# Weight staging in its own room and new instruction orders in an eight-core group-norm and convolution kernel

**Profiler page.** How to read it: one execution, slowest core, us unless ns; L and a number is a source line. 1 busy time by engine, 2 the same in 40 slices (tenths; PEclk the granted TensorE clock), 3 DMA queues, 4 the chain that set the end, 5 groups by cost and what they waited for, 6 DMA issues and landing times.

```text
span 388.5 us, 5953 instructions; the slowest of 8 cores (382.0 to 388.5 us)
## 1 busy us (share of the span) xinstructions
PE 348.0 (90%) x2192; PEld 340.8 (88%) x2192; DVE 269.1 (69%) x704; ACT 209.6 (54%) x290; POOL 136.0 (35%) x226
## 2 busy tenths in 40 slices
PE   0087955899999999999999999999999998999895
PEld 0087954899999999899999998999999997999895
DVE  2597978927666788996685779875857778832454
ACT  1525959547126664794147646972196648510353
POOL 0057880025970044476000146391000005994000
PEclk9999885779999999999999999999999999999999
DMA  7960035050000035026000233224000402020035
GB/s 172 319 221 3 0 110 166 1 168 0 2 0 2 0 137 196 0 84 224 26 3 0 80 119 133 86 84 165 2 0 1 168 2 83 0 84 0 2 126 205
DMA packets 8668, 30.81 MB, mean 79 GB/s; under 512 B 832, under 2 KB 2240, under 8 KB 8128
## 3 DMA queue, kind: packets, MB, share of 16 engines
q1 hardware_dynamic: 8640, 30.44, 22.6%
HBM read 17.59 MB, written 12.85 MB: 78 GB/s over the span
## 4 chain that ended last, share of the span: by engine, by line
PE 79%; ACT 9%; DMA 4%; DVE 4%; issue 2%; POOL 2%; SPq 0%; ACTq 0%
PE conv_ps L1395 27%; PE conv_ps L1413 13%; PE conv_ps L1366 12%; PE gram_ps L1287 10%; PE conv_ps L1374 7%; DMA x_ring<-x 4%; PE gram_ps L1290 4%; POOL w_lo L410 2%; ACT fa L500 2%; PE gram_ps L1297 2%; DVE pieces L855 2%; ACT x_ring L489 1%; ACT w_hi L590 1%; ACT square_dump L539 1%; PE stat_ps L1339 1%
## 5 line engine op out<-in xcount | busy, mean ns | idle before, releaser
L1395 PE MATMUL conv_ps<-v,w_hi 128*128 128x364 f32 (+1 forms) x384 | 101.1, 345 | 0.0
L402 POOL TENSOR_SCALAR x_ring<-x_ring,u_scale,u_shift 128x196 f32<-128x196 f32 x128 | 77.5, 621 | 26.9 <-DVE fb_lo L923 26.6
L1413 PE MATMUL conv_ps<-h,w_hi 128*128 128x392 f32 x256 | 68.6, 349 | 2.1 <-DVE x_ring L1028 1.0
L1395 PEld LDWEIGHTS conv_ps<-v,w_hi 128*128 128x128 f32 x384 | 69.0, 189 | 0.1
L1395 PE MATMUL conv_ps<-v,w_lo 128*128 128x364 f32 (+1 forms) x192 | 65.3, 340 | 0.0
L1028 DVE SCALAR_TENSOR_TENSOR x_ring<-conv_ps,bn_scale,x_ring 128x392 f32<-128x392 f32 x64 | 38.2, 620 | 16.8 <-ACT conv_ps L586 16.8
L1287 PE MATMUL gram_ps<-fa 128*128 128x196 f32 x224 | 42.5, 345 | 7.4 <-ACT fa L500 7.3
L1413 PEld LDWEIGHTS conv_ps<-h,w_hi 128*128 128x128 f32 x256 | 45.2, 188 | 3.9 <-DVE x_ring L1028 1.9
L1287 PEld LDWEIGHTS gram_ps<-fa 128*128 128x128 f32 x224 | 39.9, 201 | 8.3 <-ACT fa L500 7.0
L586 ACT ACTIVATE conv_ps<-conv_ps,bias 128x392 f32<-128x392 f32 x64 | 34.8, 556 | 22.0 <-PE conv_ps L1413 21.8
L1413 PE MATMUL conv_ps<-h,w_lo 128*128 128x392 f32 x128 | 43.5, 340 | 0.0
(11 more groups left out here) (117 smaller groups left out, 595.2 us busy)
## 6 DMA issues: line engine op xcount, KB each, us to landing
x_ring<-x SPq DMA_DIRECT2D x14, 784.0 KB, 6.9
out<-x_ring SPq DMA_DIRECT2D x14, 784.0 KB, 3.6
x_ring<-weights SPq DMA_DIRECT2D x2, 1152.0 KB, 11.9
x_ring<-weights SPq DMA_DIRECT2D x2, 1024.0 KB, 8.3
x_ring<-x SPq DMA_DIRECT2D x4, 392.0 KB, 7.1
out<-x_ring SPq DMA_DIRECT2D x4, 392.0 KB, 2.5
const<-consts SPq DMA_DIRECT2D x1, 132.0 KB, 8.0
const<-consts SPq DMA_DIRECT2D x1, 64.0 KB, 6.6
```

The lines of the kernel that those rows point to most:

```text
L402: last = nc.gpsimd.tensor_scalar(at[:, j], at[:, j], u_scale[:, n % 2:n % 2 + 1], u_shift[:, n % 2, j:j + 1], ALU.mult, ALU.add)
L1395: last = nc.tensor.matmul(to[:, :, 2 * left:2 * right], w2[w][:, k, of, dx, m * P:(m + 1) * P], rows[:, :, 2 * (left + dx - 1):2 * (right ...
L1413: last = nc.tensor.matmul(conv_ps[bank][:, 0:2 * S], w3[w][:, k, j], h2[:, t % 2, f, k], start=(k == 0 and i == 0), stop=(k == MC - 1 and ...
```

**Old kernel.**

| what | value |
|---|---|
| median of 3 runs | 390.26 us |
| the profiled execution | 390.31 us |
| its span on the slowest core (spans of all: 382.0 to 388.5) | 388.5 us |
| busy: TensorE, VectorE, ScalarE, GpSimd | 348.0, 269.1, 209.6, 136.0 us |
| mean granted TensorE clock, by core | 0.967 to 0.979 |
| TensorE's longest waits: for the first moments, for fa, for fb_hi | 13.0, 6.9, 6.4 us |

**Computes.**

```python
def _gn(v, G=32, eps=1e-5):             # group norm, 32 channels and all pixels to a group
    ...
    return ((g - m) / jnp.sqrt(s + eps)).reshape(v.shape)

# layer 0: f = _gn(x)
sq = jnp.sum(f * f, axis=1)
G = jnp.einsum('bks,bkt->bst', f, f)
d2 = jnp.maximum(sq[:, :, None] + sq[:, None, :] - 2.0 * G, 0.0)
norm = jnp.where(d2 > 0, jnp.sqrt(jnp.where(d2 > 0, d2, 1.0)), 0.0)
D_ = norm * dist
D = D_ / jnp.sum(D_, axis=1).reshape(B, S, 1)
M = ...                                 # up to 10 times M = D M, from 1 / S
x = x + M.reshape(B, 1, n, n) * f

# layer 1: h = _gn(x); kerv2d is (conv + 1) ** 2, bn an affine map per channel
h = bn(kerv2d(h, w1, 1, 0), g1, b1, m1, v1)      # 1024 -> 256, 1x1
h = bn(kerv2d(h, w2, 1, 1), g2, b2, m2, v2)      # 256 -> 256, 3x3
h = bn(kerv2d(h, w3, 1, 0), g3, b3, m3, v3)      # 256 -> 1024, 1x1
x = x + h + identity                             # identity is _gn(x)
```

**Change tried.**

- The raw weights and the identity get a room of their own, which lies where fb_lo, v and h2 lie later; all loads of the front are issued without a wait, and the writers of fb_lo, v and h2 wait for the splits instead.
- The batch norm's values are made first, and conv3's bias matmuls stand ahead of the gram of sample 2.
- `warm_up` (matmuls of constants, their result unused) is called in many places of the front: 102 matmuls instead of 24.
- The copy of the group sums out of PSUM is gone; variance, root and steps of the norms lie in PSUM beside the sums.
- The order of the lists of all engines is another, in the front, the period and the tail. The second norm of pair 0 comes ahead of the roots and gains of samples 2 and 3.

```diff
+        with nc.sbuf_tensor("weights_room", [P, F2_LO + V_COLS + H2_COLS], F32) as weights_room:
+            pass
+        fb_lo = sb("fb_lo", [P, 2, CJ, S], F32R)
...
-        group = [sb(f"group{n}", [P, 2, 2]) for n in range(2)]
-        var = [sb(f"var{n}", [P, 2]) for n in range(2)]
-        std = [sb(f"std{n}", [P, 2]) for n in range(2)]
+        var, std, steps = ([stat_pair(n, at) for n in range(2)] for at in (32, 34, 36))
...
             load_w2(0)
-            sp.wait_ge(eye_done, 1)
-            sp.wait_ge(w1_lo, 1)
             load_w2(1)
-            sp.wait_ge(w2_lo, 1)
             sp.dma_start(w3_raw, weights[:, W1 + W2:]).then_inc(w3_loaded, 16)
-            sp.wait_ge(w2_lo, 2)
-            load(4)
-            load(5)
-            sp.wait_ge(w3_lo, MC)
-            sp.wait_ge(bias_3_summed, 1)
-            load(6)
-            load(7)
+            for n in range(4, 2 * SLOTS):
+                load(n)
...
             def group_var(n, j):
                 dve.wait_ge(group_summed[n], j + 1)
-                nc.vector.tensor_copy(group[n][:, :, :].rearrange("p s e -> p (s e)"), stat_ps[n][:, 0:4]
-                                      ).then_inc(var_chain[n], 1)
...
# ScalarE, the front
+            root_bn()
+            root_var(0, 0)
             center(0, 0)
-            root_var(0, 0)
+            f1_of(0)
             w1_hi_of()
-            f1_of(0)
...
-            root_d(2)
-            root_d(3)
-            gain_of(2)
-            gain_of(3)
-            w3_hi_of(0)
             root_var(1, 0)
             center(1, 0)
             f2_hi_of(0, 0)
             f2_hi_of(1, 0)
             f2_hi_of(0, 1)
+            f2_hi_of(1, 1)
+            root_var(0, 2)
+            root_d(2)
+            center(0, 4)
+            root_d(3)
+            gain_of(2)
+            f1_of(4)
+            gain_of(3)
...
# TensorE, the front
             spread_m(1)
+            warm_up(3)
+            bias_of_conv3()
+            warm_up(3)
+            gram(2)
             warm_up(6)
-            gram(2)
+            sum_group(1, 0)
+            sum_group(0, 2)
+            warm_up(3)
             gram(3)
             warm_up(6)
             add_rows(2)
+            warm_up(3)
             add_rows(3)
+            warm_up(6)
+            conv1(0, 0, True)
             sum_rows(2)
+            conv1(0, 1, True)
+            spread_m(2)
+            warm_up(3)
             sum_rows(3)
-            sum_group(1, 0)
...
-            bias_of_conv3()
-            conv1(0, 0, False)
             conv1(0, 1, False)
             gram(4)
+            sum_group(1, 1)
+            warm_up(24)
+            add_rows(4)
+            warm_up(3)
             conv1(1, 0, True)
```

More of the change, by code:

```diff
@@ L38 @@
 U_ROW = 3 * MID
+F2_LO = 2 * CJ * S
+V_COLS = POINTS * MC * 2 * 2 * HALF
+H2_COLS = 2 * 2 * MC * 2 * S
 BN_COLS = MC + MC + CJ
@@ L119, in build, with stat_pair @@
         stat_ps = [ctx.enter_context(nc.psum_tensor(f"stat_ps{n}", [P, 512], F32)) for n in range(2)]
+        def stat_pair(n, at):
+            return stat_ps[n][:, at:at + 2]
+        group_mean_of = [stat_ps[n][:, 0:4].rearrange("p (s e) -> p s e", e=2)[:, :, 0] for n in range(2)]
+        group_square_of = [stat_ps[n][:, 0:4].rearrange("p (s e) -> p s e", e=2)[:, :, 1] for n in range(2)]
+        var, std, steps = ([stat_pair(n, at) for n in range(2)] for at in (32, 34, 36))
         dist0 = const[:, 0:S]
@@ L123, in build @@
         group_mean = const[:, S + S1:CONSTS]
[L126 to L130, removed]
+        w1_raw = weights_room[:, 0:W1]
+        eye_raw = weights_room[:, W1:F2_LO][:, 0:P]
+        w2_raw = [weights_room[:, at:at + POINTS * U_ROW].rearrange("p (i n) -> p i n", i=POINTS)
+                  for at in (F2_LO, F2_LO + POINTS * U_ROW)]
+        w3_raw = weights_room[:, F2_LO + V_COLS:F2_LO + V_COLS + W3]
         outer_rows = h1[:, :, :, :].rearrange("p k y c -> p (k y c)")[:, 0:U_ROW]
@@ L614, in period @@
                 t, n = 2 * q, 4 * q
+                root_d(n + 2)
+                square3(t - 2, 2)
+                f2_hi_of(n)
+                square3(t - 2, 3)
+                root_d(n + 3)
+                square3(t - 2, 4)
                 square3(t - 2, 5)
                 square3(t - 2, 6)
-                root_d(n + 2)
                 square3(t - 2, 7)
+                gain_of(n + 2)
                 f2_hi_of(n + 1)
                 square3(t - 1, 0)
-                root_d(n + 3)
                 square3(t - 1, 1)
-                gain_of(n + 2)
+                square_of_x1(n + 2)
+                square3(t - 1, 2)
                 gain_of(n + 3)
+                square3(t - 1, 3)
+                square_of_x1(n + 3)
+                root_var(1, t + 1)
                 square1(t, 0)
-                square_of_x1(n + 2)
                 square1(t, 1)
[L628 to L634, removed]
                 square3(t - 1, 4)
@@ L639, in period @@
                 v_hi_of(t, 0)
-                center(0, n + 5)
+                v_hi_of(t, 1)
+                center(0, n + 4)
+                root_var(0, t + 2)
+                square1(t + 1, 0)
                 square3(t - 1, 6)
-                v_hi_of(t, 1)
+                f1_of(n + 4)
                 square3(t - 1, 7)
-                square1(t + 1, 0)
-                f1_of(n + 5)
                 square1(t + 1, 1)
                 v_hi_of(t + 1, 0)
+                center(0, n + 5)
+                f1_of(n + 5)
                 root_d(n + 4)
                 v_hi_of(t + 1, 1)
+                copy_point_2(q, 0)
+                gain_of(n + 4)
                 root_d(n + 5)
-                copy_point_2(q, 0)
+                center(0, n + 6)
+                root_var(0, t + 3)
                 copy_point_2(q, 1)
-                root_var(0, t + 3)
-                gain_of(n + 4)
-                center(0, n + 6)
                 gain_of(n + 5)
@@ L724, in _ @@
             copy_point_2(0, 1)
+            root_var(0, 3)
+            gain_of(4)
+            gain_of(5)
             center(0, 6)
[L726 to L729, removed]
             square_of_x1(4)
@@ L921, in f2_lo_of @@
                 js = f2_js(n, half)
+                if n == 0:
+                    dve.wait_ge(w1_lo, 1)
+                    dve.wait_ge(eye_done, 1)
                 dve.wait_ge(f2_hi, f2_signals(n, half))
@@ L1050, in period @@
                 t, n = 2 * q, 4 * q
-                new_m(n + 2)
+                add_last(t - 2, 1)
+                damp(n + 2)
+                add_last(t - 2, 2)
+                diag_of(n + 3)
+                f2_lo_of(n)
+                clamp(n + 3)
+                new_m(n + 2)
+                add_last(t - 2, 3)
+                damp(n + 3)
+                add_last(t - 2, 4)
+                add_last(t - 2, 5)
+                add_last(t - 2, 6)
+                add_last(t - 2, 7)
+                x1_of(n + 2)
@@ L1052, in period @@
                 add_last(t - 1, 0)
-                clamp(n + 3)
+                new_m(n + 3)
                 f2_lo_of(n + 1)
-                damp(n + 3)
+                x1_of(n + 3)
                 add_last(t - 1, 1)
-                new_m(n + 3)
-                x1_of(n + 2)
-                x1_of(n + 3)
+                add_last(t - 1, 2)
+                add_last(t - 1, 3)
+                group_var(1, t + 1)
+                center(1, n + 2)
+                center(1, n + 3)
+                scale_of(1, t + 1)
@@ L1075, in period @@
-                add_last(t - 1, 5)
-                add_last(t - 1, 6)
-                v_lo_of(t, 0)
-                add_last(t - 1, 7)
-                v_of(t + 1, 0)
+                group_var(0, t + 2)
+                add_last(t - 1, 5)
+                v_lo_of(t, 0)
+                scale_of(0, t + 2)
+                v_of(t + 1, 0)
+                add_last(t - 1, 6)
+                v_lo_of(t, 1)
+                add_last(t - 1, 7)
+                v_lo_of(t + 1, 0)
+                diag_of(n + 4)
@@ L1080, in period @@
                 clamp(n + 4)
-                v_lo_of(t, 1)
-                v_lo_of(t + 1, 0)
+                v_of(t + 1, 1)
+                v_lo_of(t + 1, 1)
+                diag_of(n + 5)
                 damp(n + 4)
-                diag_of(n + 5)
-                v_of(t + 1, 1)
+                stat_pieces(n + 6)
+                new_m(n + 4)
+                stat_pieces(n + 7)
                 clamp(n + 5)
-                new_m(n + 4)
-                v_lo_of(t + 1, 1)
-                stat_pieces(n + 6)
+                moments_of(t + 3)
@@ L1127, in _ @@
             group_var(0, 0)
-            variances_of_bn()
-            center(0, 1)
             scale_of(0, 0)
             eye_of()
+            center(0, 1)
+            stat_pieces(2)
             w1_lo_of()
-            stat_pieces(2)
+            diag_of(0)
             stat_pieces(3)
             moments_of(1)
-            diag_of(0)
+            diag_of(1)
+            clamp(0)
             group_var(0, 1)
```

(230 more changed lines are left out.)

171 lines of the change are left out of this document (74 added, 97 removed).

**Estimate beforehand.** TensorE was taken to bound the kernel, nearly always busy from conv2 of the first quad on, so only that stretch's start could move: 390.3 - 16 (earlier start) + 2.5 (late operands, middle) = 377 us, range 370 to 384.

**Effect.** Change in run time: +2.7%.

The changed kernel takes 400.04 us (median of four executions, 399.77 to 400.09; a fifth, left out of the median, took 409.05 us). The kernel before, timed with it, takes 390.03 us (388.95, 389.80 and 390.26 us, and once 427.51). The ratio is 1.0267, with a 95% interval of 1.0225 to 1.0308: slower, where faster was forecast. The profiled execution took 399.77 us; the page is that of core 0.

A forecast was written before the change was run, and what follows sets the result against it.

The forecast's parts named there:

- Warm-ups keep the clock up: Front, pair 0: with warm-ups holding the clock and bias matmuls moved to an earlier wait, conv1 and gram fit 12.3 us.
- The time of the front: Up to conv2 of the first quad: its start moves from 99.6 us to near 83.5, 16 us earlier.
- late operands: In the front: operands that arrive late take back 2 to 3 us of the 16 us gained.
- fill a wait: Front: the bias matmuls, which stood 4.8 us inside conv1 of pair 0's stretch, move into an earlier wait.
- The middle: From conv2 of the first quad on: TensorE is busy 89.1 of 90 us, so at most 1 us gain.
- The danger named: Every quad: new orders make TensorE wait on VectorE's adds and clamps, 5 us in each of three, giving 391 us.
- Early weight loads need no earlier slots: Loads of the front: issuing weight loads early requires no earlier slots; no separate time was put on it.
- the sum: Whole kernel: 390.3 - 16 + 2.5 = 377 us, faster by over 2% with chance 0.85.

**Why the prediction was wrong.**

Forecast were 377 us, 13 us less than before; the changed kernel takes 400.04 us, 10 us more.

The main cause is a hold of TensorE's clock at 0.81 of full speed, which the 45 warm-ups of the first 35 us bring on in nearly every execution of the changed kernel. In the profile of the changed kernel the clock falls at 22 us and comes back at 182 us, and a core so held takes 20.0 us longer: in one execution held cores ended at up to 397.9 us and the two free ones at 377.9 and 378.8 us. With those 45 warm-ups alone taken out the kernel took 383.3 us, beside 399.6 us with them on the same chip in the same session. Cores are held or free in pairs; counted over all executions, four pairs to each, 2 of 20 were held without the 45 and 36 of 40 with them. The kernel before had no such hold in the profiled execution of 390.3 us.

- **"Warm-ups keep the clock up" failed.** This step gave the warm-ups a gain, pair 1's conv1 and gram in 12.3 us, and put their price at nothing. The forecast knew two levels of the clock, full and half, and read a wait filled with matmuls as free. On a free core the clock does stay at 1.00 from 48 us until 376, and the 12.3 us came true. But in the changed kernel TensorE works almost without a gap from 12.9 us on, on all cores at once, and from 22 or 23 us on stands at 0.81 on six of eight cores. The fall needs neither the loads (the same fall with the DMA queues at 0 GB/s from 19 to 23 us) nor data in the warm-ups (the same fall with zeros, on all eight cores). The gain was small besides: with all 102 warm-ups taken out, conv2 of the first quad started at 91.7 to 92.4 us on the free cores of one trace, against 91.1 and 92.0 us with them. The Trainium skill, "TensorE: Matmul & The Clock Gate", section "Seeing it yourself", describes a peak-current limiter that takes a die to 13/16 of the clock, 81.2%, once three of its cores run dense matmuls, and holds it while the load lasts. The level agrees with the trace's 0.81. The rest differs: cores 4 and 5 were held while 6 and 7 of the same die ran at 1.00, and the clock came back at 182 us with TensorE as busy as ahead of it.
- **The time of the front was right in kind and optimistic in size.** On the free core conv2 of the first quad started at 91.1 us; forecast were 83.5, with 2 to 3 us added for late operands, and 99.6 was measured before. Conv1 of pair 0 started at 57.6 us instead of the estimated 53.5. The second norm's sums were ready early, at 42.8 us, as read. But the bias matmuls do not simply fill a wait: they take 4.6 us, the clock falls to half from 38 to 45 us, and the gram behind them takes 4.5 us instead of 3.2, so that TensorE comes to this norm's group sum only at 48.4 us. Conv1 of pair 1 started at 78.9 us instead of 71: the gains of samples 2 and 3, which its norm stands behind, waited for TensorE, which had the first conv1 parts of pair 0 ahead of them (ScalarE idle 4.75 us up to 64.3 us). The 2 to 3 us put down for late operands were 7.6 us.
- **The middle gained 2.1 us, where at most 1 us was put down.** From conv2 of the first quad to the end both free cores take 286.8 us (377.9 less 91.1 on one), where each of the eight cores before took 288.7 to 289.0 us. The reordered lists made no new waits: the longest behind the front is 0.7 us. The danger named, that VectorE's adds would stop TensorE in every quad, did not come. "Early weight loads need no earlier slots" put the early loads at nothing; no run takes them back alone. When the loads from conv2's weights on were held until 26 us, the free cores ended at 391.7 to 396.5 us, so the time of loads does count here.
- **Without the hold the sum would have come near.** 377.9 and 378.8 us on the free cores are spans; with the 1.9 us between the slowest span and the time of that execution they are about 380 us, an estimate, in the range of 370 to 384. It is near 377 partly by luck, as the front came 5 us later than forecast and the middle a little earlier. A kernel without any warm-up took 381.9 us in the one execution of ten in which no pair was held.
- **The verdict belongs to the condition of the chip.** The changed kernel took 400 us in both timings. The kernel before took 390 us in the first and 406 us in the second, where its own clock was at 0.90 on nearly all cores; against that the same change has a ratio of 0.981 (0.976 to 0.987).

Not settled is what makes the same kernel before stay free at one time and be held at another: in the second timing it was held in 25 of 28 pairs, though its first warm-up stands only at 31 us in its profile. So early warm-ups are not the only way into the hold, and every run that takes them out was made in that second condition. Without any warm-up 17 of 40 pairs of the changed kernel were still held, in the traces mostly from 85 us on, behind a rise of the clock at 80 us, and on one pair of eight from 26 us on. Why gram and conv1 at full clock in the same front bring the hold less often without the early warm-ups is open. Whether the early warm-ups alone would have brought the hold on the kernel before where it was free was not seen: 28 of them added to it changed nothing (408.6 us, ratio 1.000), but it was held there anyway.

**What to carry to other kernels.**

Warm-up matmuls are no free filling when all cores of a chip run: look at every core's clock first, and place them only where a real rise from the low clock stands on the path. Here 45 early ones won some 2 us of front and cost 16 us, while with the later ones kept, 24 of them in a 6 us wait, fewer cores were held than with none at all (2 of 20 pairs against 17 of 40). When the profile says that an engine is busy all the time, count the instructions in a window and look at the granted clock beside it: 663 against 733 in 110 us showed what the busy share of 100% hid. And compare cores within one execution: here a free pair stood beside three held ones and gave the price of the hold, 20 us, without another run.

**What the runs showed of the hardware.**

- There is a third clock level beside half and full, 0.81. It lasts about 160 us from its fall in most traces (22 to 182 us, 25 to 186, 26 to 186, 86 to 248; once 49 to 251), and ends though TensorE is as busy behind that point as ahead of it.
- A held core does not lose 19%. In the stretch from 60 to 170 us it started 663 matmuls against 733, 10% fewer; groups of four conv1 matmuls start 0.81 us apart against 0.71; over the 160 us it lost 20.0 us.
- The hold goes by pairs of cores and differs between pairs and executions of one kernel. Two falls stood behind a visible rise of the clock: at 85 us where it rose at 80, at 49 where it rose at 45.
- The clock does not always come back: in an execution of the changed kernel, and in one of the same kernel with its warm-ups on zeros, four cores had a mean of 0.816, and these took 422.9 and 422.6 us. By that mean, the only thing that is known of them, the level was there nearly all the time.
- The same kernel can differ by 16 us (390 and 406 us) with the condition of the chip, so a ratio of two kernels holds only for executions side by side.
